# A graph layer with two edge walks: four late tiles a span in a ring of sixteen, rank by a maximum, squares and directions taken once between the walks

## The chip, the cores and the metric

The kernel runs on one core of one Trainium2 chip. The metric is the device time of one execution in microseconds (us), the median of several runs; less is better. PE is the matrix engine (TensorE), PEld its weight loads, DVE the vector engine, ACT the scalar engine, POOL the GpSimd engine, SP the engine that here only issues DMAs.

## The reference, cut to what matters

There are 12500 nodes with 128 features, and 200000 edges (src, dst, weight), in order of dst. The first layer, in short:

```
h = relu(x @ W_ft + b_ft);  pos = h[:, :3]
dpos = pos[src] - pos[dst]
dist = norm(dpos);  direction = dpos / (dist + 1e-8);  dir_sum = direction.sum()
transformed = h[src] @ W_conv + b_conv
for each of 4 views i:
    v    = factor * min(dist / max(dist), v_obs[i])
    aberr = sqrt(1 - v*v) / (1 + v * dir_sum)
    agg_i = segment_sum(transformed * aberr, dst)
```

The four sums are normalised over the nodes, go through two dense layers, and are added to x under a layer norm (x1). The second layer takes relu(x1 @ W.T + b) of the dst node of every edge, times weight / degree, summed by src; then a second layer norm. The second layer wants the edges grouped by src, so the first walk over the edges also writes a table of edges sorted by blocks of 256 src nodes.

## The kernel before, in words

A tile is 128 edges (one on each partition), a unit is TPU = 5 tiles, a span is two units, so 1280 edges. There are NG = 157 spans and NU = 314 units. The program is a row of stages, with a barrier of all engines between them; inside a stage each engine runs its own list of instructions, in order, and they meet at semaphores. The stages of the profile are these.

1. Node rows (about 0 to 110 us): `node_table` gets a row of 132 numbers for each node, the 128 of `transformed` and then the position.
2. **Walk 1** (about 130 to 1800 us), a loop over the spans. POOL gathers the src rows of the first EARLY = 7 tiles of the span by indirect DMA, one instruction a tile (L847), and SP stores them to `gathered4`. The last LATE = 3 tiles are "late": only the positions of their src nodes are needed here, and they are found without a gather. For these PE spreads the low part of each src number over the partitions (`spread_late`, L968), ACT turns it into a one-hot matrix by an Abs and a Relu (`find`, L900 and L904), PE picks the positions of every node with that low part (`pick_late`, L1017, three matmuls a tile), and DVE masks by the high part (L1111) and sums (L1125, a sum over 98 numbers that lie 3 apart). The dst positions come in the same way from a window of 56 nodes (`spread_slots` L958, two `find`, `pick_positions` L1005). DVE then subtracts (L1129, L1131), squares (L1134) and sums (L1136 into `dist`, L1137 into `dirs`). Beside it the edges are ranked: DVE marks the block of each edge (`mark`, L1094), PE counts the earlier edges of the same block (`count_earlier`, L977 and L981), DVE multiplies the counts by the marks, sums and keeps a running maximum (`rank`, L1144, L1147, L1149), makes a one-hot of the rank and two tables of values (L1150, L1156), PE sums these to records (`record`, L994), ACT takes them out of PSUM (`take`), DVE finds their place (`place`) and POOL scatters them (L859). The orders of the work of a span q are the functions `body` of each engine; for PE: `spread_slots` twice, `count_earlier`, `spread_late`, `record` of span q-1, `pick_positions`, `pick_late`. All the spreads share one PSUM tensor `pr`, so a spread waits until ACT's Abs has read the one before. ACT stages the indices of span q+1 when the gathered rows of span q-1 have landed, and then does the `find`s of span q; POOL's gather of span q waits for those indices, for the store of span q-2 and for DVE's `measured` of span q-2.
3. **Between the walks** (about 1804 to 1888 us): `dist` and `dirs` of all 1570 columns become the four rows `aberr`, in a chain on DVE with roots on ACT; POOL does two reductions over the partitions (the farthest distance; a flag).
4. **Walk 2** (about 1890 to 2590 us): for each span SP loads the 7 stored tiles, and POOL gathers the rows of the 3 late tiles from `node_table` (L1572) into the same buffer. The buffers form a ring of ALL = 4 spans; the gather waits for ACT's copy of the indices (`stage_late`, two spans ahead) and for the matmuls of the span four before. DVE makes a 0/1 matrix and three weighted ones for each unit (L1492, L1499), ACT the fourth (L1526), PE sums the ten tiles into PSUM (L1559), DVE adds to the running window (L1484), ACT shifts the window (L1538), SP stores it.
5. Statistics over the nodes, the dense layers, the second layer (about 2590 to 4587 us).

Of the kernel before, what the change touches and what calls it, by code (L numbers as in the profile page):

```python
# [4 lines left out]
P = 128  # L5
F = 128
VIEWS = 4
ROW = 132
TPU = 5
WIN = 56  # L10
# [4 lines left out]
LATE = 3  # L15
EARLY = 2 * TPU - LATE
# [85 lines left out]
def resnorm_gnn(nc, x, src, dst, edge_weight, W_ft, b_ft, W_conv, b_conv, velocity_factor,  # L102
# [29 lines left out]
    NOWHERE = float(P * BUCKET)  # L132
    assert ZERO_PART * ZERO_PARTS * P == REGIONS * REGION * 2 and CELL <= WIN and NT < P
# [17 lines left out]
    with top:  # L151
# [129 lines left out]
        def is_grouped():  # L281
            return nc.values_load(grouped_flag[0:1, 0:1], min_val=0, max_val=1) == 1

# [406 lines left out]
        with nc.If(is_sorted()):  # L690

            with ExitStack() as ctx:
# [3 lines left out]
                src_row = [tensor(ctx, f"w_src_row{h}", [P, EARLY, ROW]) for h in range(2)]  # L696
                slots = tensor(ctx, "w_slots", [P, SPT], BF16)
# [3 lines left out]
                grid_rest = tensor(ctx, "w_grid_rest", [P, NT, 3])  # L701
                grid_parts = tensor(ctx, "w_grid_parts", [P, 3, NT, 3], BF16)
                apart = tensor(ctx, "w_apart", [P, TPU * P], BF16)
                pick = [tensor(ctx, f"w_pick{a}", [WIN, TPU * P], BF16) for a in range(2)]
# [3 lines left out]
                tile_start_i = tensor(ctx, "w_tile_start_i", [P, NT, 3], I32)  # L708
                tile_start = tensor(ctx, "w_tile_start", [P, NT, 3])
# [15 lines left out]
                masked = tensor(ctx, "w_masked", [P, LATE, NT, 3])  # L725
                late_pos = tensor(ctx, "w_late_pos", [P, LATE, 3])
                dst_pos = tensor(ctx, "w_dst_pos", [P, SPT, 3])
                dpos = tensor(ctx, "w_dpos", [P, SPT, 3])
                square = tensor(ctx, "w_square", [P, SPT, 3])
# [3 lines left out]
                ranked = tensor(ctx, "w_ranked", [P, SPT, NB], BF16)  # L733
                slot_no = tensor(ctx, "w_slot_no", [P, SPT])
                slot_max = tensor(ctx, "w_slot_max", [P, SPT])
# [6 lines left out]
                pr = bank(ctx, "w_pr", [P, 1024])  # L742
                pg = [bank(ctx, f"w_pg{a}", [P, NT, 3]) for a in range(LATE)]
# [83 lines left out]
                def _(pool):  # L827
                    nc.gpsimd.iota(tile_start_i[:, :, :], [[P, NT], [0, 3]], base=0,
# [9 lines left out]
                                            channel_multiplier=-1).then_inc(consts_made, 1)  # L838

# [32 lines left out]
                def _(act):  # L872
# [7 lines left out]
                    def stage_slots(q):  # L880
                        if outside(q):
                            return
                        after(act, spread, 3 * q.c - 1)
                        nc.scalar.copy(slots[:, :], slot_b[:, tiles(q)]).then_inc(slots_ready, 1)

                    def stage_late(q):
                        if outside(q):
                            return
                        after(act, spread, 3 * q.c)
# [5 lines left out]
                    def find(q, n, to, rows_, width, free, free_at):  # L895

                        at = 3 * q.c + n
# [6 lines left out]
                        nc.scalar.activation(to[:, :], apart[0:rows_, 0:width], ACT.Relu,  # L904
                                             bias=one_c[0:rows_, 0:1], scale=-1.0).then_inc(pick_ready, 1)

# [25 lines left out]
                    def body(q):  # L932
                        stage_index(q.back(-1))
                        if not outside(q):
                            find(q, 0, pick[0], WIN, TPU * P, picked, q.c)
                            find(q, 1, pick[1], WIN, TPU * P, picked, q.c)
                        stage_slots(q.back(-1))
                        cast_hot(q)
                        if not outside(q):
                            find(q, 2, pick_lo, P, LATE * P, grid_picked, LATE * q.c)  # L940
# [12 lines left out]
                def _(pe):  # L953
                    def spread_slots(q, a):
                        pe.wait_ge(slots_ready, q.c + 1)
                        after(pe, seen, 3 * q.c + a)
                        for k in range(TPU):
                            last = nc.tensor.matmul(pr[0:WIN, k * P:(k + 1) * P],  # L958
                                                    slots[:, a * TPU + k:a * TPU + k + 1]
                                                    .to_broadcast([P, WIN]),  # L960
# [3 lines left out]
                    def spread_late(q):  # L964
                        pe.wait_ge(late_staged, q.c + 1)
                        pe.wait_ge(seen, 3 * q.c + 2)
# [32 lines left out]
                    def pick_positions(q):  # L999
                        pe.wait_ge(pick_ready, 3 * q.c + 2)  # L1000
                        pe.wait_ge(win_split, q.c + 1)
                        after(pe, measured, q.c)
                        for a in range(2):
                            for k in range(TPU):
                                last = nc.tensor.matmul(pd[:, a, k, :],  # L1005
                                                        pick[a][:, k * P:(k + 1) * P],
# [5 lines left out]
                    def pick_late(q):  # L1012
                        pe.wait_ge(pick_ready, 3 * q.c + 3)
                        after(pe, masked_ready, q.c)
                        for a in range(LATE):
                            for j in range(3):
                                last = nc.tensor.matmul(  # L1017
                                    pg[a][:, :, :].rearrange("p t c -> p (t c)"),
                                    pick_lo[:, a * P:(a + 1) * P],
                                    grid_parts[:, j, :, :].rearrange("p t c -> p (t c)"),  # L1020
# [19 lines left out]
                def _(dve):  # L1040
                    nc.vector.memset(zeros[:, :], 0.0).then_inc(zeros_ready, 1)
                    chain = Chain(dve, end_step)
                    for held, value in ((ones_b, 1.0), (one_c, 1.0), (slot_max, 0.0), (reached, 0.0), (start, 0.0),
# [5 lines left out]
                    dve.wait_ge(consts_made, 5)  # L1049
# [31 lines left out]
                    def split(chain, high, middle, low, rest, whole):  # L1081
# [6 lines left out]
                          grid_rest[:, :, :], pos_grid[:, :, :]).then_inc(grid_split, 1)  # L1088
# [1949 lines left out]
```

## Time and profile before

| what | value |
|---|---|
| runs | 4598.59, 4603.95, 4607.48 us; median 4603.95 |
| profiled execution, first to last instruction | 4587.1 us, 16.9 us under that median; for the execution itself no other time is given |
| busy, of the span | PE 76%, PEld 63%, DVE 81%, ACT 50%, POOL 67% |
| mean granted clock of TensorE | 0.899 |

The span is cut here by stage, since the stages have different limits. A share of busy time over the whole span says little; what counts is which engine runs without a gap in a stage, and what the others wait for. Durations and starts are in us from the start of the span, means in ns.

### The profile page before, as it was taken

How to read it: one execution, taken by the hardware profiler on the slowest of the kernel's cores; microseconds unless marked ns; L12 is line 12 of the kernel's file. 1: busy time of each engine (PE TensorE's matmuls, PEld its weight loads, DVE VectorE, ACT ScalarE, POOL GpSimd, SP SyncE). 2: the span in 40 equal slices, each digit the busy share in tenths (PEclk: the TensorE clock that was granted, in tenths of full speed). 3: DMA queues.
4: the chain of work that ended last, by engine and by line, in shares of the span. 5: the costliest groups of instructions: out<-in, count | busy, mean ns of one | idle time of the engine just before them, and what ended most of it. 6: DMA issues, size and time to landing. Idle time of an engine off the chain costs nothing. (4 is left out here: it accounts for less than half of the span.)

```text
span 4587.1 us, 106714 instructions
## 1 busy us (share of the span) xinstructions
PE 3470.5 (76%) x25519; PEld 2895.8 (63%) x25519; DVE 3716.1 (81%) x10412; ACT 2273.3 (50%) x5788; POOL 3084.3 (67%) x3150
## 2 busy tenths in 40 slices
PE   6477777777777774499889548859888888888888
PEld 4355555555555553488888437747777777777777
DVE  2888888888888888988888766658888888888887
ACT  3455555555555554477777324434444444444443
POOL 3577777777777775366677303657777777777775
PEclk9788888888888887799999879979999999999999
DMA  5333333333433333377777855542222222222222
GB/s 145 98 109 107 109 109 108 107 107 109 109 109 109 109 109 77 104 205 208 203 206 206 234 162 156 168 125 62 62 62 63 63 61 62 62 63 62 60 63 52
DMA packets 524577, 516.19 MB, mean 113 GB/s; under 512 B 292085, under 2 KB 422977, under 8 KB 524503
## 3 DMA queue, kind: packets, MB, share of 16 engines
q1 hardware_dynamic: 380662, 275.56, 21.2%
q0 software_dynamic: 100432, 205.17, 18.5%
q10 hardware_dynamic: 43409, 34.61, 2.4%
q8 instruction: 31, 0.51, 0.0%
q14 instruction: 43, 0.35, 0.0%
HBM read 345.17 MB, written 169.87 MB: 112 GB/s over the span
## 5 line engine op out<-in xcount | busy, mean ns | idle before, releaser
L2393 POOL DMA_INDIRECT edge_room<-h_table,g_at_dst x1176 | 1124.3, 956 | 370.5 <-issue 334.9
L847 POOL DMA_INDIRECT w_src_row<-node_table,w_at_src x1099 | 1105.2, 1006 | 339.4 <-issue 266.4
L1559 PE MATMUL w_pw<-w_weighed,w_row_in 128*128 128x224 f32 x3140 | 625.7, 356 | 170.1 <-ACT w_weighed L1526 107.7
L1559 PEld LDWEIGHTS w_pw<-w_weighed,w_row_in 128*128 128x128 f32 x3140 | 583.7, 190 | 212.0 <-issue 178.7
L1572 POOL DMA_INDIRECT w_row_in<-node_table,w_at_late x471 | 482.2, 1024 | 250.5 <-issue 195.3
L2503 PE MATMUL g_ps<-edge_room,g_same 128*128 128x129 f32 x4704 | 620.6, 280 | 0.0
L2503 PEld LDWEIGHTS g_ps<-edge_room,g_same 128*128 128x128 f32 x4704 | 582.6, 194 | 39.4 <-issue 7.7
L958 PE MATMUL w_pr<-ident_b,w_slots 128*56 128x128 bf16 x1570 | 167.1, 246 | 504.5 <-ACT w_apart L900 465.9
L2484 PE MATMUL g_pw<-g_held,g_pick 128*128 x1764 | 390.7, 331 | 201.9 <-DVE edge_room L2625 85.3
L2601 DVE TENSOR_SCALAR g_same<-g_iota_f,g_lo,g_record 128x256 f32<-128x256 f32 x1323 | 483.3, 420 | 0.0
L958 PEld LDWEIGHTS w_pr<-ident_b,w_slots 128*56 128x56 bf16 x1570 | 108.5, 118 | 569.8 <-ACT w_apart L900 486.0
L1526 ACT ACTIVATE w_weighed<-w_put,aberr_room 128x56 f32<-128x56 f32 x1570 | 398.4, 329 | 106.6 <-DVE w_put L1492 95.9
L2625 DVE TENSOR_REDUCE edge_room<-g_pw 128x128 f32<-128x384 f32 x588 | 321.1, 553 | 124.3 <-PE g_pw L2484 121.3
L1499 DVE TENSOR_TENSOR w_weighed<-w_put,aberr_room 128x280 f32<-128x280 f32 x942 | 367.9, 446 | 41.3
L994 PE MATMUL w_rec<-w_vals,w_hot_f 128*49 128x112 f32 x3140 | 399.6, 292 | 1.9 <-issue 1.9
L2410 ACT ACTIVATE src_lo<-g_iota_f,g_neg_lo 128x256 bf16<-128x256 f32 x588 | 249.1, 494 | 273.3 <-DVE g_result L2673 273.3
L994 PEld LDWEIGHTS w_rec<-w_vals,w_hot_f 128*49 128x49 f32 x3140 | 364.0, 145 | 27.5 <-issue 17.4
L2484 PEld LDWEIGHTS g_pw<-g_held,g_pick 128*128 128x128 bf16 x1764 | 171.9, 97 | 329.7 <-issue 282.5
L900 ACT ACTIVATE w_apart<-w_pr,w_neg_p 56x640 bf16<-56x640 f32 (+1 forms) x471 | 338.2, 718 | 51.5 <-PE w_pr L968 18.0
L877 ACT COPY w_at_src<-src_i 128x7 int32 (+1 forms) x157 | 30.9, 197 | 558.9 <-DMA w_src_row<-node_table,w_at_src 525.8
L2515 PE MATMUL g_ps<-edge_room,g_win_same 128*128 128x129 f32 x2352 | 294.6, 278 | 0.0
L981 PE MATMUL w_pf<-w_hot,w_ones_b 128*128 128x441 bf16 (+8 forms) x1413 | 287.2, 375 | 0.0
(331 smaller groups left out, 6813.8 us busy)
## 6 DMA issues: line engine op xcount, KB each, us to landing
gathered<-w_src_row SPq DMA_DIRECT2D x157, 462.0 KB
w_row_in<-gathered SPq DMA_DIRECT2D x157, 462.0 KB
aggT<-w_total SPq DMA_DIRECT2D x157, 224.0 KB
aggT<-w_zeros ACTq DMA_DIRECT2D x157, 159.5 KB
a_in<-aggT SPq DMA_DIRECT2D x50, 500.0 KB
a_again<-aggT SPq DMA_DIRECT2D x24, 1024.0 KB, 7.0
edge_room<-h_table,g_at_dst POOLq DMA_INDIRECT x1176, 2.5
w_src_row<-node_table,w_at_src POOLq DMA_INDIRECT x1099
```

The costliest lines, as they stand in the source:

```text
L847: pool.indirect_dma_start(src_row[q.h][:, k, :], None, node_table, bass.IndirectOffsetOnAxis(ap=at_src[q.h][:, k:k + 1], axis=0),).then_in ...
L900: nc.scalar.activation(apart[0:rows_, 0:width], pr[0:rows_, 0:width], ACT.Abs, bias=neg_p[0:rows_, 0:1]).then_inc(seen, 1)
L994: last = nc.tensor.matmul(rec[0:NB, :, :], hot_f[q.h][:, t, :], vals[q.h][:, :, t, :], start=(t == 0), stop=(t == SPT - 1))
L1499: last = nc.vector.tensor_tensor(weighed[b % 4][:, :, v, :], put[b % 4][:, :, :], aberr[:, v, here].unsqueeze(2).to_broadcast([P, TPU, WIN ...
L1526: last = nc.scalar.activation(weighed[b % 4][:, k, v, :], put[b % 4][:, k, :], ACT.Copy, scale=aberr[:, v, bass.ds(u * TPU + k, 1)])
L1559: last = nc.tensor.matmul(pw[b % 4][:, :, :], row_in[s][:, b % 2 * TPU + k, 0:F], weighed[b % 4][:, k, :, :], start=(k == 0), stop=(k == T ...
L1572: pool.indirect_dma_start(row_in[s][:, EARLY + a, :], None, node_table, bass.IndirectOffsetOnAxis(ap=at_late[s][:, a:a + 1], axis=0),).the ...
L2393: pool.indirect_dma_start(h_row[r][:, j, 0:F], None, h1_table, bass.IndirectOffsetOnAxis(ap=at_dst[r][:, j:j + 1], axis=0),).then_inc(rows ...
L2484: last = nc.tensor.matmul(pw[j % 2][:, :, :].rearrange("p s f -> p (s f)"), pick[e][:, j, i, :], held[:, bass.ds(tile + i, 1), :, :].rearr ...
L2503: last = nc.tensor.matmul(ps[q.h][t][:, :], same[r][:, j, t * P:(t + 1) * P], rows_of(q, r, j), start=(r == 0 and j == 0), stop=False, ski ...
L2601: last = nc.vector.tensor_scalar(same[r][:, j, :], iota_f[:, :], lo[r][:, j:j + 1], record[r][:, j, 1:2], ALU.is_equal, ALU.mult)
L2625: nc.vector.tensor_reduce(win_row[e][:, j, 0:F], pw[j % 2][:, :, :].rearrange("p s f -> p f s"), axis=AX.X, op=ALU.add).then_inc(reduced, 1)
```

## The change

It has four parts.

- LATE is 4 and EARLY 6: walk 1 gathers and stores six tiles a span; four are late.
- The late rows of walk 2 go into buffers of their own, a ring of RING = 16 spans, with one set of index tiles and semaphores for each. The gathers of the first 16 spans (64 instructions) move to POOL's list in the stage between the walks, with the two reductions put after 4 and after 12 of them. In walk 2 a gather waits for the matmuls of the span 16 before. The loops of walk 2 are unrolled over 16 spans instead of 4.
- The diagonal of the matrix that counts earlier edges becomes 4096, so that the rank is the maximum over the blocks; one reduction takes the place of a product and a sum, and the running maximum goes (all ranks are kept, and reduced once after the walk).
- `dpos` of all edges is kept. The squares (one ACT instruction), their sum and `dirs` (two DVE reductions of 4710 numbers to 1570) are taken once between the walks.

There are four PSUM banks `pg` instead of three, and `pr` has one bank instead of two. The ten slots are spread in sets of 4, 4 and 2 tiles, and the orders on PE and ACT change. The masks and the position grid are laid out so that the sum over 98 numbers reads neighbours.

```diff
-LATE = 3
+LATE = 4
+RING = 16
+                SETS = ((0, 4), (4, 4), (8, 2))
-                pr = bank(ctx, "w_pr", [P, 1024])
-                pg = [bank(ctx, f"w_pg{a}", [P, NT, 3]) for a in range(LATE)]
+                pr = bank(ctx, "w_pr", [P, 4 * P])
+                pg = [bank(ctx, f"w_pg{a}", [P, 3, NT]) for a in range(LATE)]
 # walk 1, ACT, body(q)
                         stage_index(q.back(-1))
-                            find(q, 0, pick[0], ...); find(q, 1, pick[1], ...)
-                        stage_slots(q.back(-1))
+                            find_slots(q, 0)
                         cast_hot(q)
+                            find_slots(q, 1); find_slots(q, 2)
+                        stage_slots(q.back(-1))
                             find(q, 3, pick_lo[:, :], P, LATE * P, grid_picked, LATE * q.c)
 # walk 1, PE, body(q)
                             spread_slots(q, 0)
+                            count_earlier(q)
                             spread_slots(q, 1)
-                            count_earlier(q)
-                            spread_late(q)
                         record(q.back(1))
+                            spread_slots(q, 2)
                             pick_positions(q)
+                            spread_late(q)
                             pick_late(q)
 # walk 1, DVE, rank(q)
-                        nc.vector.tensor_tensor(ranked[:, :, :], pf[:, :, :], hot[q.h][:, :, :], ALU.mult)
-                        chain.link(nc.vector.tensor_reduce(slot_no[:, :], ranked[:, :, :], op=ALU.add))
-                        nc.vector.tensor_tensor(slot_max[:, :], slot_max[:, :], slot_no[:, :], ALU.max)
+                        nc.vector.tensor_reduce(slot_no[:, tiles(q)], pf[:, :, :], axis=AX.X, op=ALU.max)
 # between the walks
+                nc.scalar.activation(squares[:, :, :], dpos[:, :, :], ACT.Square)
+                pool.wait_ge(late_staged, RING)
+                for s in range(RING):
+                    if s == 4:  # wait for far, reduce it over the partitions
+                    if s == 12: # wait for crowd, reduce it over the partitions
+                    gather_late(pool, s)          # LATE indirect DMAs into late_row[s]
+                for s in range(RING):
+                    nc.vector.tensor_copy(at_late[s][:, :], src_i[:, s * 2 * TPU + EARLY:(s + 1) * 2 * TPU])
+                nc.vector.tensor_reduce(dirs[:, :], dpos[:, :, :], axis=AX.X, op=ALU.add)
+                chain.link(nc.vector.tensor_reduce(dist[:, :], squares[:, :, :], axis=AX.X, op=ALU.add))
 # walk 2, ACT: indices of span g + RING, staged at span g
+                        act.wait_ge(late_in[s], 16 * LATE * (i + 1))
 # walk 2, POOL
-                        gate(pool, unit_summed, 2 * (g - ALL + 1), pool_passed)
+                            gate(pool, unit_summed, 2 * (RING * i + s + 1), pool_passed)
+                            gather_late(pool, s)
-                    rounds(pool, RR, serve, RLAST, ALL)
+                    rounds(pool, RR - 1, serve, RLAST, RING)
```

## Rows read from the trace of the kernel before

**Rows 1.** POOL's groups, 400 to 1600 us: name, count, busy us, mean ns, idle before
```profile
L847 POOL DMA_INDIRECT w_src_row<-node_table,w_at_src x801 | 803.7, 1003 | 244.1 <-issue 192.0 <-DMA sorted_table<-w_rec_sb,w_at_cell 30.8 <-DVE edge_room L1137 15.8
L859 POOL DMA_INDIRECT sorted_table<-w_rec_sb,w_at_cell x114 | 118.3, 1037 | 34.7 <-issue 30.2 <-DVE w_at_cell L1173 4.6
```

**Rows 2.** Waits, 400 to 1600 us: who waited for whom, us, times, longest
```profile
ACT w_at_src L877 <- DMA w_src_row<-node_table,w_at_src: 392.9, 114, 5.3
```

**Rows 3.** Timeline between the walks
```profile
1806.97 1.79 DVE L1363 TENSOR_REDUCE far<-edge_room 128x1 f32<-128x1570 f32 x1 [1.64 <-ACT edge_room L1336]
...
1809.67 9.97 DVE L1366 RECIPROCAL work<-work 128x1570 f32<-128x1570 f32 x1
...
1888.11 0.14 DVE L1409 TENSOR_SCALAR grouped_flag<-crowd_all 1x1 int32<-1x1 f32 x1
```

**Rows 4.** Timeline, the first and the last DVE instruction of walk 2's spans
```profile
1893.58 0.45 DVE L1492 TENSOR_TENSOR w_put<-count_f,edge_room 128x280 f32<-128x280 f32 x1
...
2587.90 0.39 DVE L1484 TENSOR_TENSOR w_total<-w_total,w_pw 128x224 f32 x1 [1.50 <-PE w_pw L1559]
```

**Rows 5.** POOL's group, 1930 to 2560 us, columns as in rows 1
```profile
L1572 POOL DMA_INDIRECT w_row_in<-node_table,w_at_late x431 | 441.4, 1024 | 189.4 <-issue 136.1 <-ACT w_at_late L1516 31.3 <-PE w_pw L1559 22.1
```

**Rows 6.** Busy time by stage: length; PE, PEld, DVE, ACT, POOL; clock
```profile
2000.00:2300.00 300.00, 271.42 (x1366) 252.67 (x1364) 263.21 (x681) 214.16 (x817) 207.99 (x205) 1.00 0.79 206
```

**Rows 7.** DVE in the timeline, one span of walk 1: start, us, instruction
```profile
1771.83 0.67 DVE L1094 TENSOR_TENSOR w_hot<-w_hi_iota,w_bucket 128x490 bf16<-128x490 bf16 x1
...
1773.14 1.38 DVE L1111 SCALAR_TENSOR_TENSOR w_masked<-w_tile_start,w_late_hi,w_pg 128x294 f32<-128x294 f32 x3
...
1774.73 1.32 DVE L1125 TENSOR_REDUCE w_late_pos<-w_masked 128x9 f32<-128x882 f32 x1
...
1776.18 0.18 DVE L1129 TENSOR_TENSOR w_dpos<-w_src_row,w_dst_pos 128x21 f32<-128x21 f32 x1
...
1777.01 0.66 DVE L1144 TENSOR_TENSOR w_ranked<-w_pf,w_hot 128x490 bf16<-128x490 f32 x1
...
1778.49 0.73 DVE L1150 TENSOR_TENSOR w_slot_hot<-count_f,w_slot_no 128x560 f32<-128x560 f32 x1
...
1781.21 0.67 DVE L1094 TENSOR_TENSOR w_hot<-w_hi_iota,w_bucket 128x490 bf16<-128x490 bf16 x1
```

**Rows 8.** PE and ACT in the timeline of the same span
```profile
1773.99 0.79 ACT L900 ACTIVATE w_apart<-w_pr,w_neg_p 56x640 bf16<-56x640 f32 x1
...
1774.83 0.46 PE L958 MATMUL w_pr<-ident_b,w_slots 128*56 128x128 bf16 x5 [2.34 <-ACT w_apart L900]
...
1775.22 0.38 PE L977 MATMUL w_pf<-w_hot,w_before_b 128*128 128x490 bf16 x1
...
1776.58 0.34 PE L968 MATMUL w_pr<-ident_b,w_late_lo 128*128 128x128 bf16 x3
...
1776.85 2.12 PE L994 MATMUL w_rec<-w_vals,w_hot_f 128*49 128x112 f32 x20
...
1777.88 0.57 ACT L900 ACTIVATE w_apart<-w_pr,w_neg_p 128x384 bf16<-128x384 f32 x1
...
1778.48 0.61 ACT L904 ACTIVATE w_pick_lo<-w_apart,w_one_c 128x384 bf16<-128x384 bf16 x1
...
1779.23 1.31 PE L1017 MATMUL w_pg<-w_grid_parts,w_pick_lo 128*128 128x294 bf16 x9
```

**Rows 9.** Half-microsecond windows: length, PE busy (count), granted clock, DMA share, GB/s
```profile
810.50:811.00 0.50, 0.00 (x0) 0.70 0.00 0
...
2749.50:2750.00 0.50, 0.00 (x0) 1.00 0.00 0
```

**Rows 10.** Timeline at the start of walk 1, a gather beside a wide DVE instruction
```profile
143.98 1.79 DVE L1066 SCALAR_TENSOR_TENSOR w_pair<-dst_i,src_i 128x1570 f32<-128x1570 int32 x1
144.37 2.23 POOL L847 DMA_INDIRECT w_src_row<-node_table,w_at_src  x1 [0.30 <-issue]
```

**Rows 11.** PE's timeline near 507 us, the clock at half
```profile
507.58 3.43 PE L994 MATMUL w_rec<-w_vals,w_hot_f 128*49 128x112 f32 x20
```

More of the change, by code:

```diff
@@ L882, in stage_slots @@
                             return
-                        after(act, spread, 3 * q.c - 1)
+                        after(act, spread, 4 * q.c - 1)
                         nc.scalar.copy(slots[:, :], slot_b[:, tiles(q)]).then_inc(slots_ready, 1)
@@ L888, in stage_late @@
                             return
-                        after(act, spread, 3 * q.c)
+                        after(act, spread, 4 * q.c)
                         after(act, masked_ready, q.c - 1)
@@ L903, in find, with find_slots @@
                         after(act, free, free_at)
-                        nc.scalar.activation(to[:, :], apart[0:rows_, 0:width], ACT.Relu,
+                        nc.scalar.activation(to, apart[0:rows_, 0:width], ACT.Relu,
                                              bias=one_c[0:rows_, 0:1], scale=-1.0).then_inc(pick_ready, 1)
+                    def find_slots(q, n):
+                        t, k = SETS[n]
+                        find(q, n, pick[:, t * P:(t + k) * P], WIN, k * P, picked, q.c)
                     def cast_hot(q):
@@ L953, in _, with spread_slots @@
                 def _(pe):
-                    def spread_slots(q, a):
+                    def spread_slots(q, n):
                         pe.wait_ge(slots_ready, q.c + 1)
-                        after(pe, seen, 3 * q.c + a)
-                        for k in range(TPU):
+                        after(pe, seen, 4 * q.c + n)
+                        t, m = SETS[n]
+                        for k in range(m):
                             last = nc.tensor.matmul(pr[0:WIN, k * P:(k + 1) * P],
-                                                    slots[:, a * TPU + k:a * TPU + k + 1]
-                                                    .to_broadcast([P, WIN]),
+                                                    slots[:, t + k:t + k + 1].to_broadcast([P, WIN]),
                                                     ident_b[:, :], start=True, stop=True)
@@ L1042, in _ @@
                     chain = Chain(dve, end_step)
-                    for held, value in ((ones_b, 1.0), (one_c, 1.0), (slot_max, 0.0), (reached, 0.0), (start, 0.0),
+                    for held, value in ((ones_b, 1.0), (one_c, 1.0), (reached, 0.0), (start, 0.0),
                                         (in_cell[0], 0.0), (in_cell[1], 0.0)):
@@ L1334, in _ @@
                     .rearrange("b (p j) w -> p b (j w)", p=P)).then_inc(pre_record_in, 16)
+                nc.scalar.activation(squares[:, :, :], dpos[:, :, :], ACT.Square)\
+                    .then_inc(dpos_squared, 1)
                 act.wait_ge(squares_ready, 1)
@@ L1514, in stage_late @@
                     def stage_late(g, i, s):
-                        after(act, late_in[s], 16 * LATE * i)
-                        nc.scalar.copy(at_late[s][:, :], src_i[:, bass.ds(g * (2 * TPU) + EARLY, LATE)])\
+                        act.wait_ge(late_in[s], 16 * LATE * (i + 1))
+                        nc.scalar.copy(at_late[s][:, :],
+                                       src_i[:, bass.ds((g + RING) * (2 * TPU) + EARLY, LATE)])\
                             .then_inc(late_staged[s], 1)
@@ L1702, in _ @@
                 def _(pool):
+                    for s in range(RING):
+                        pool.wait_ge(late_in[s], 16 * LATE)
                     def scatter(g):
@@ L1777, in _ @@
                         pool.wait_ge(a_stored[s], 16 * (NT // 2))
+        late_room.close()
+        walk_room.close()
         pre_rows = [tensor(top, f"pre_rows{j}", [P, NB, F + 1])[:, :, :] for j in range(EARLY_TILES - 1)]
```

206 lines of the change are left out of this document (105 added, 101 removed).

## The prediction

> **What bounds the kernel now.** I read the page's slices first for the stages, then the groups of each engine inside a stage, then the waits, then one span in the timeline.
>
> In walk 1 POOL never rests. Its gathers take 803.7 busy plus 244.1 of gaps for 801 of them, so 1.308 us each, and its scatters (118.3 + 34.7) / 114 = 1.342 [rows 1]. Seven gathers and one scatter are 10.50 us a span, and 157 spans 1648 us, which is the length of the stage. The gaps are nearly all "issue", 0.3 us an instruction: POOL waits for nobody. ACT does wait, 3.4 us a span, for gathered rows to land [rows 2], and PE waits for ACT behind it. So the walk goes at POOL's pace.
>
> Between the walks DVE is a chain: from the reduction of the farthest distance to the flag 81 us pass, much of it in reciprocals of 9.97 [rows 3]. POOL is nearly idle there.
>
> Walk 2 takes 2587.90 + 0.39 - 1893.58 = 694.7 us, 4.42 a span [rows 4]. There three gathers of 1.024 + 0.30 are 3.97, and POOL has some time left, as it waits for ACT's index copies and for PE [rows 5]. DVE (263 of 300 us) and PE (271) are the full ones [rows 6].
>
> **The change part by part.** The profiled span is 4587.1 and the median of the runs 4603.95, 16.9 more; I keep that difference and add the sum to the median.
>
> *Walk 1, POOL.* A gather goes: 6 x 1.308 + 1.342 = 9.19 us a span. If nothing else binds, the walk is 1.31 x 157 = 206 us shorter. So I look for what is late next.
>
> *Walk 1, DVE.* At the end of the walk, where DVE has no gap, mark to mark takes 1781.21 - 1771.83 = 9.38 [rows 7]. A fourth mask adds 1.38 / 3 = 0.46. The sum over the masks reads 1176 numbers instead of 882; at the rate of a contiguous reduction (1.79 for 1570 [rows 3]) that is 1.34 against 1.32, at the old rate 1.76; I take +0.05, since the numbers are neighbours now (bounds 0 and 0.44). From the first subtraction to the rank 0.83 pass, of which two subtractions and one wait remain, 0.25: -0.58. From the rank's product to the one-hot 1.48 pass, of which one reduction remains, 0.69, if a maximum out of PSUM costs what the product out of PSUM does: -0.79. Sum 8.52. DVE is not the bound, but it is near.
>
> *Walk 1, PE and ACT.* Here is the step that I think decides. The new order makes one ring of both engines, since `spread_late` now stands behind `pick_positions`, which stands behind the last set of slots, which stands behind `record`, and `pick_late` ends the round. From [rows 8], at full clock: `pick_late` 12/9 x 1.31 = 1.75; spread of 4 tiles 4/5 x 0.39 = 0.31; count 1776.58 - 1775.22 = 1.36; second spread 0.31; record and positions 1779.23 - 1776.85 = 2.38; spread of 2 tiles 0.18; late spread 4/3 x 0.34 = 0.45. That is 6.74 on PE. ACT's part: Abs takes 0.57 at 384 columns and 0.79 at 640, so 0.46 at 256 and 0.68 at 512; Relu likewise 0.50 and 0.72; Abs and Relu of the two-tile set and of the late set, 2.36. Six handoffs at 0.05 (Abs ended at 1774.78, the spread began at 1774.83) are 0.3. The round is 9.40 us. With each instruction let run to its end before the next it would be 9.8. Before, this ring was shorter and hidden, as the late spread, its Abs and its Relu ran beside count and record.
>
> So POOL wants 9.19, the PE-ACT ring 9.40 to 9.8, DVE 8.5 plus what it waits for ACT at `place`. Three chains so close, with gathers that vary, cost a little each; I take 9.6. Walk 1: (9.6 - 10.50) x 157 = -141 us. Bounds: -206 at POOL's pace, -80 at 9.99.
>
> *The clock in walk 1.* In this walk PE stood still for 3 us in each span, and the granted clock fell to 1.2 GHz near the end of that ([rows 9], the first line). The gaps of the new ring are 1.0 and 1.5 us; after a gap of 1.85 us in the dense stage the clock was still 2.4 GHz (the second line). So I count full clock, and the ring above is priced at it.
>
> *Between the walks.* DVE gets 16 small copies (0.1 each, bounds 0.06 and 0.3), and two reductions of 4710 numbers at 1.07 ns and 0.15 fixed, which is what 1.79 for 1570 gives as an estimate: 2 x 5.1. Together +12 us on DVE's chain. The square on ACT (4710 numbers, about 4.1 us by its 1570-wide activations' pace) lies beside the copies and the first reduction. POOL gets 64 gathers, 64 x 1.31 = 84 us, plus two reductions over the partitions, from about 2 us after the start. DVE's chain is then some 96 us, so POOL is just hidden. The farthest distance is wanted about 30 us in; 16 gathers before it take 21. Bounds of the stage: +10 and +78 (next paragraph).
>
> What speaks against this: a gather beside a two-input DVE instruction of 1.79 us took 2.23 us [rows 10], and about 35 of DVE's 96 us are such instructions or scalar ones of 1 us. If all 64 gathers took 2.23 + 0.30, POOL would need 162 us and the stage would be 66 longer than DVE's chain. I take no such loss, since most of DVE's time there is reciprocals and reductions, for which no row shows a gather beside it. The Trainium skill, GPSIMD Engine Reference, section 1 (Specifications), says that the SBUF interfaces are shared with VectorE, with contention for DVE instructions in a 2-port mode or with two SBUF inputs. By that rule the reciprocals, with one input, are harmless unless they run in such a mode; the trace agrees for the two-input case, and shows nothing for the other.
>
> *Walk 2.* 141 spans x 4 = 564 gathers remain in the walk. At 1.024 busy plus 0.30 they are 1.32 each, 5.3 us a span, against 4.42 for the span before. Now POOL binds, and the ring of 16 only delays that. Length: the first gather can start when span 0 is summed, two spans' time or 9 us in; 564 x 1.32 = 744; landing and the last sums 4. That makes 757, +63 us. Bounds: walk 1's 1.308 gives +56; if all gaps in [rows 5] stay, 1.464, it is +144. I take the near one, as the waits for ACT and PE in that row go with the ring. POOL's new wait for unit sums 16 spans back is never late; ACT's new wait for late rows in front of its products is late by as much as POOL is, and holds up PE only, which needs those rows anyway. The longer loop bodies I cost at nothing: no row shows a stall that grows with them.
>
> *The rest.* One more mask on POOL and one more line on DVE before walk 1, each a fraction of a microsecond: +1. The ring's semaphores are cleared behind a barrier after walk 2: +2, estimated from the 5.3 us between the flag and the first product of walk 2 [rows 3, 4], which hold a barrier and other work (bounds 0 and 5).
>
> Sum: -141 + 12 + 63 + 3 = -63, so 4604 - 63 = 4541 us.
>
> **The rivals.**
>
> *A, POOL still paces walk 1.* For it: it has no gap now, and the ring's terms are modelled matmul ends. Against: the ring's plain sum is already longer. At 9.19 the walk gives 206: 4604 - 206 + 78 = 4476.
>
> *B, the clock falls in walk 1.* For it: it falls in each span now, and a record then takes 3.43 instead of 2.12, 1.62 times [rows 11, 8]. Against: the shorter gaps. If some 3 us of each round (`pick_late`, a spread, part of the count) run at half clock, the ring is 1.9 longer, 11.5; walk 1 is then 157 us longer than now, and the time 4839. It turns into a loss when the ring passes 10.0.
>
> *C, the gathers between the walks are stretched* by DVE's wide instructions, as in [rows 10], all of them: +66, so 4607. Half of them: about 4565.
>
> *D, slower: walk 2 pays more than walk 1 saves.* One mechanism: POOL's pitch in walk 2 stays at 1.464 with every gap that it has now. For it: the gathers are a little longer there than in walk 1, 1.024 against 1.003. Against: the named waits go. Then walk 2 is +144, and the time 4622. It decides from a pitch of 1.43 on.
>
> **How the numbers follow.** Chances: forecast 0.56 (its own range 4505 to 4585, walk 1 at 9.4 to 9.85), A 0.18, B 0.08, C 0.08, D 0.10. The range takes in A and reaches D: 4470 to 4625, and leaves out B and the ends of the others. About 0.2%, 9 us, is what a measurement can tell from no change. The forecast and A are faster but for its upper tail, C in part: 0.78 faster; 0.06 the same; 0.16 slower, from B, D and tails.
>
> **What would show it.** Right: walk 1 at 9.4 to 9.85 us a span, its clock near 1.00, ACT no longer waiting for gathered rows at L877's copy but for PE's spreads, and PE for the late Relu; walk 2 at about 757 us with PE waiting for late gathers and POOL without waits; DVE's chain between the walks about 96 us, POOL done before it. Wrong: POOL without gaps in walk 1 (A), a mean clock under 0.9 there (B), POOL still gathering when the flag is set (C), walk 2 above 800 (D), or walk 2 below 700, which would say that gathers get faster when DVE is less busy.

## The result: slower by 2.7%, and the profile after

| | before | after |
|---|---|---|
| median | 4601.27 us (4596.41 to 4607.48, 4 runs) | 4726.99 us (4717.85 to 4730.79, 4 runs) |
| ratio | | 1.027, 95% interval 1.025 to 1.029 |
| profiled span | 4587.1 | 4729.2 |
| mean granted clock | 0.899 | 0.887 |

The forecast was 4541, the range ended at 4625. By stage, from the two profiled executions (walk 1 from its first Abs to the first instruction of the next stage; walk 2 from the first put to the end of the last add):

| stage | before | after | difference | forecast |
|---|---|---|---|---|
| walk 1 | 1651.6 | 1694.0 | +42 | -141 |
| between the walks | 89.6 | 114.1 | +24.5 | +12 |
| walk 2 | 694.7 | 763.4 | +69 | +63 |
| the rest | | | +6.5 | +3 |

Nearly all of the miss lies in walk 1.

**Walk 1.** POOL's groups of the changed kernel, 400 to 1600 us (line, count, busy, mean ns, idle before), then the waits of the same stretch and its busy time by engine with the granted clock behind it:

```profile
L856 POOL DMA_INDIRECT w_src_row<-node_table,w_at_src x672 | 714.1, 1063 | 351.0 <-issue 178.6 <-DVE dpos L1149 156.8 <-DVE w_at_cell L1183 15.5
L868 POOL DMA_INDIRECT sorted_table<-w_rec_sb,w_at_cell x112 | 102.2, 913 | 34.1 <-issue 34.1
```
```profile
ACT w_apart L909 <- PE w_pr L974: 370.7, 268, 3.2
...
PE w_pg L1033 <- ACT w_pick_lo L913: 171.8, 112, 1.5
POOL w_src_row L856 <- DVE dpos L1149: 156.8, 90, 3.3
```
```profile
400.00:1600.00 1200.00, 904.76 (x7382) 631.91 (x7379) 902.40 (x2238) 714.32 (x1791) 815.18 (x784) 0.82 0.33 94
```

A round is the walk's work on one span. 672 / 6 = 112 rounds in 1200 us are 10.71 each, where [rows 1] had 801 / 7 = 114.4, 10.49. The gaps of POOL are no longer only "issue" as there: it now waits 1.4 us a round for `dpos`. ACT's wait for gathered rows [rows 2] is gone; ACT waits for PE and PE for ACT. So the ring of PE and ACT does pace the walk, as forecast. But it takes 10.7 and not 9.4 to 9.8, and the granted clock is 0.82 of 2.4 GHz. PE in the timeline, one round:

```profile
902.32 0.63 PE L974 MATMUL w_pr<-ident_b,w_slots 128*56 128x128 bf16 x4
902.88 0.57 PE L992 MATMUL w_pf<-w_hot,w_before_b 128*128 128x490 bf16 x1
...
904.36 0.41 PE L974 MATMUL w_pr<-ident_b,w_slots 128*56 128x128 bf16 x4
904.60 2.08 PE L1009 MATMUL w_rec<-w_vals,w_hot_f 128*49 128x112 f32 x20
906.51 0.28 PE L974 MATMUL w_pr<-ident_b,w_slots 128*56 128x128 bf16 x2
907.89 0.40 PE L1021 MATMUL w_pd<-w_win_parts,w_pick 56*128 56x9 bf16 x10 [1.10 <-ACT w_pick L913]
908.23 0.40 PE L983 MATMUL w_pr<-ident_b,w_late_lo 128*128 128x128 bf16 x4
910.16 3.12 PE L1033 MATMUL w_pg<-w_grid_parts,w_pick_lo 128*128 128x294 bf16 x12 [1.53 <-ACT w_pick_lo L913]
913.21 0.54 PE L974 MATMUL w_pr<-ident_b,w_slots 128*56 128x128 bf16 x4
```

The order and the two gaps are those of the forecast (1.10 and 1.53 against "1.0 and 1.5"). What differs is `pick_late`: 3.12 us for 12 matmuls, against [rows 8] 1.31 for 9, so 1.75. Windows over the same gap (length; busy PE, PEld, DVE, ACT, POOL; clock) show why:

```profile
908.50:909.00 0.50, 0.12 (x3) 0.00 (x0) 0.50 (x2) 0.34 (x1) 0.33 (x1) 1.00 0.00 0
909.00:909.50 0.50, 0.00 (x0) 0.00 (x0) 0.50 (x1) 0.47 (x2) 0.36 (x1) 1.00 0.07 2
909.50:910.00 0.50, 0.00 (x0) 0.00 (x0) 0.02 (x1) 0.50 (x1) 0.50 (x1) 1.00 0.51 135
910.00:910.50 0.50, 0.34 (x2) 0.25 (x3) 0.00 (x0) 0.50 (x6) 0.34 (x1) 0.62 0.04 1
910.50:911.00 0.50, 0.50 (x4) 0.31 (x3) 0.14 (x1) 0.22 (x3) 0.36 (x1) 0.50 0.46 159
...
913.00:913.50 0.50, 0.50 (x5) 0.29 (x4) 0.50 (x2) 0.00 (x0) 0.33 (x1) 0.50 0.00 0
913.50:914.00 0.50, 0.50 (x6) 0.29 (x4) 0.50 (x3) 0.21 (x1) 0.50 (x1) 0.97 0.58 135
```

The clock goes from 2.4 to 1.2 GHz just as the second gap ends, and is back at 913.5. The matmuls in between, `pick_late` and the spread behind it, are the ones that end the ring.

**Between the walks.** DVE, then POOL, in the timeline of the changed kernel:

```profile
1845.22 1.23 DVE L1382 COPY at_late<-src_i 128x4 int32<-128x4 int32 x16 [3.78 <-PEq L165]
1846.36 5.05 DVE L1385 TENSOR_REDUCE edge_room<-dpos 128x1570 f32<-128x4710 f32 x1
...
1856.80 0.98 DVE L1391 TENSOR_SCALAR edge_room<-edge_room 128x1570 f32<-128x1570 f32 x1
...
1878.04 1.79 DVE L1412 TENSOR_TENSOR work<-speed,edge_room 128x1570 f32<-128x1570 f32 x1
1879.87 0.98 DVE L1414 TENSOR_SCALAR work<-work 128x1570 f32<-128x1570 f32 x1
1880.88 9.96 DVE L1415 RECIPROCAL work<-work 128x1570 f32<-128x1570 f32 x1
...
1940.87 0.14 DVE L1440 TENSOR_SCALAR grouped_flag<-crowd_all 1x1 int32<-1x1 f32 x1
1955.63 3.63 DVE L1505 MEMSET w_total<- 128x896 f32 x4 [14.62 <-PEq L165]
1959.29 0.45 DVE L1525 TENSOR_TENSOR w_put<-count_f,edge_room 128x280 f32<-128x280 f32 x1
```
```profile
1856.75 1.15 POOL L1310 DMA_INDIRECT late_row<-node_table,at_late  x1 [0.30 <-issue]
...
1866.26 0.94 POOL L1310 DMA_INDIRECT late_row<-node_table,at_late  x1 [0.30 <-issue]
1873.16 1.00 POOL L1369 PARTITION_ALL_REDUCE far_all<-far  x1 [5.96 <-issue]
...
1878.31 2.65 POOL L1310 DMA_INDIRECT late_row<-node_table,at_late  x1 [0.30 <-issue]
1881.27 0.94 POOL L1310 DMA_INDIRECT late_row<-node_table,at_late  x1 [0.30 <-issue]
...
1947.93 0.94 POOL L1310 DMA_INDIRECT late_row<-node_table,at_late  x1 [0.30 <-issue]
```

DVE's chain to the flag, which answers to [rows 3], takes 95.8 us; 96 was forecast. POOL was to be done before it. It gathers until 1948.87, 8 us past the flag, and DVE then stands 14.6 us before walk 2, where it stood 1.7 before the change. A gather takes 0.94 beside a reciprocal. The one at 1878.31 takes 2.65: it ends at 1880.96, when the two-input instruction and the one-input one behind it are both over. A one-input instruction by itself is enough: the gather at 1856.75 takes 1.15 and ends 0.12 after the TENSOR_SCALAR beside it. Of the 64 gathers 12 are longer than 1.0, by 14 us together, and all 12 lie beside a TENSOR_SCALAR or a two-input instruction; 6 more POOL stood before its reduction, in a row that names no releaser.

**Walk 2** (POOL's group, 2050 to 2450 us, and the last add; they answer to [rows 5] and [rows 4]):

```profile
L1310 POOL DMA_INDIRECT late_row<-node_table,at_late x303 | 307.8, 1016 | 92.3 <-issue 90.5 <-PE w_pw L1596 1.8
```
```profile
2722.33 0.39 DVE L1517 TENSOR_TENSOR w_total<-w_total,w_pw 128x224 f32 x1 [8.45 <-PE w_pw L1596]
```

400.1 / 303 = 1.32 a gather and no wait: POOL is full, and the walk takes 763 us, with 757 forecast.

### The profile page after: what moved, and what is told of

It reads as the page before. It is cut to its first block and busy times, and to the rows that moved or that the text cites. A ratio compares the mean times of both kernels' runs of the same rounds, so it can differ in the third digit from the quotient of the medians.

```text
span 4729.2 us, 106550 instructions
## 1 busy us (share of the span) xinstructions
PE 3600.1 (76%) x26147; PEld 2940.5 (62%) x26147; DVE 3621.7 (77%) x9802; ACT 2371.6 (50%) x6087; POOL 3128.8 (66%) x3151
## 5 line engine op out<-in xcount | busy, mean ns | idle before, releaser
L856 POOL DMA_INDIRECT w_src_row<-node_table,w_at_src x942 | 1003.5, 1065 | 496.7 <-issue 249.9
L1310 POOL DMA_INDIRECT late_row<-node_table,at_late x628 | 648.1, 1032 | 216.1 <-issue 184.1
L909 ACT ACTIVATE w_apart<-w_pr,w_neg_p 56x512 bf16<-56x512 f32 (+1 forms) x628 | 395.4, 630 | 660.0 <-PE w_pr L974 535.9
L1033 PE MATMUL w_pg<-w_grid_parts,w_pick_lo 128*128 128x294 bf16 x1884 | 446.5, 418 | 240.8 <-ACT w_pick_lo L913 240.8
L1596 PE MATMUL w_pw<-w_weighed,w_row_in 128*128 128x224 f32 x1884 | 409.8, 369 | 216.1 <-ACT w_weighed L1561 162.2
L1596 PEld LDWEIGHTS w_pw<-w_weighed,w_row_in 128*128 128x128 f32 x1884 | 360.8, 197 | 254.8 <-issue 179.1
L1033 PEld LDWEIGHTS w_pg<-w_grid_parts,w_pick_lo 128*128 128x128 bf16 x1884 | 238.6, 134 | 393.7 <-ACT w_pick_lo L913 267.8
L1009 PE MATMUL w_rec<-w_vals,w_hot_f 128*49 128x112 f32 x3140 | 326.6, 259 | 0.0
L913 ACT ACTIVATE w_pick<-w_apart,w_one_c 56x512 bf16<-56x512 bf16 (+1 forms) x471 | 306.3, 650 | 15.4
L1596 PE MATMUL w_pw<-w_weighed,late_row 128*128 128x224 f32 x1256 | 274.1, 363 | 18.9 <-DMA late_row<-node_table,at_late 18.7
```

What stands on the lines that cost most here:

```text
L856: pool.indirect_dma_start(src_row[q.h][:, k, :], None, node_table, bass.IndirectOffsetOnAxis(ap=at_src[q.h][:, k:k + 1], axis=0),).then_in ...
L909: nc.scalar.activation(apart[0:rows_, 0:width], pr[0:rows_, 0:width], ACT.Abs, bias=neg_p[0:rows_, 0:1]).then_inc(seen, 1)
L1009: last = nc.tensor.matmul(rec[0:NB, :, :], hot_f[q.h][:, t, :], vals[q.h][:, :, t, :], start=(t == 0), stop=(t == SPT - 1))
L1033: last = nc.tensor.matmul(pg[a][:, :, :].rearrange("p c t -> p (c t)"), pick_lo[:, a * P:(a + 1) * P], grid_parts[:, j, :, :].rearrange("p ...
L1310: pool.indirect_dma_start(late_row[s][:, a, :], None, node_table, bass.IndirectOffsetOnAxis(ap=at_late[s][:, a:a + 1], axis=0),).then_inc( ...
L1596: last = nc.tensor.matmul(pw[b % 4][:, :, :], row, weighed[b % 4][:, k, :, :], start=(k == 0), stop=(k == TPU - 1))
```

## The experiments

Each run stands against the kernel before on the same chip, and chips differ (its median there was 4596 to 4621), so times are given as ratios. A round, in us, is 1200 over the number of rounds in POOL's gathers from 400 to 1600 us, as above; clock is that of the same stretch; the stage between the walks and walk 2 are as above, in us.

| run | what | ratio (95%) | round | clock | between | walk 2 |
|---|---|---|---|---|---|---|
| | before | 1 | 10.49 | 0.83 | 89.6 | 694.7 |
| | after | 1.027 (1.025 to 1.029) | 10.71 | 0.82 | 114.1 | 763.4 |
| e1 | both gaps filled | 0.992 (0.990 to 0.994) | 9.81 | 0.93 | 114.1 | 763.6 |
| e6 | first gap filled | 1.007 (1.006 to 1.009) | 10.24 | 0.87 | 114.1 | 762.6 |
| e7 | second gap filled | 1.007 (1.005 to 1.009) | 10.24 | 0.87 | 114.1 | 761.6 |
| e2 | two calls exchanged | 0.978 (0.975 to 0.980) | 9.38 | 0.89 | 114.1 | 764.7 |
| e8 | exchanged and filled | 0.972 (0.971 to 0.974) | 9.28 | 1.00 | 114.1 | 767.8 |
| e10 | e8, DVE's old work back | 0.991 (0.989 to 0.993) | 9.69 | 1.00 | 114.1 | 759.7 |
| e9 | before, gap filled | 1.006 (1.005 to 1.008) | 10.62 | 0.90 | 89.6 | 704.4 |
| e3 | three late units | 1.013 (1.011 to 1.015) | 10.58 | 0.86 | 100.8 | 760.5 |
| e5 | three, ring of 8 | 1.011 (1.009 to 1.013) | 10.61 | 0.86 | 100.3 | 735.2 |
| e4 | ring of 8 | 1.028 (1.026 to 1.030) | 10.70 | 0.82 | 100.6 | 802.0 |

**e1, both gaps filled.**

```diff
+                    def fill(q, n):
+                        after(pe, masked_ready, q.c)
+                        to = pg[0][:, :, :].rearrange("p c t -> p (c t)")[:, 0:P]
+                        for _ in range(n):
+                            nc.tensor.matmul(to, ident_b[:, :], ident_b[:, :], start=True, stop=True)
 ...
+                            fill(q, 8)
                             pick_positions(q)
                             spread_late(q)
+                            fill(q, 10)
                             pick_late(q)
```

> The changed kernel with eight idle 128x128 matmuls of TensorE in each walk-1 round ahead of pick_positions and ten ahead of pick_late, into the bank pg[0] that pick_late overwrites; they stand in the two gaps (1.10 and 1.53 us) in which TensorE waits for Abs and Relu. Theory (the clock): these gaps let TensorE fall to half clock, which costs 12 matmuls of pick_late 3.12 instead of some 1.75 us, and the spread and count behind them another 0.3 to 0.6; with the gaps filled the granted clock of walk 1 goes to about 1.00, a round falls from 10.7 to 9.2 to 9.7 us (POOL alone wants 6 x 1.308 + 1.342 = 9.19), so 4727 - 158 x (1.0 to 1.5) = 4490 to 4570. Rival (the chain through ACT and DVE is long at any clock, and the slow matmuls stand beside it): the clock rises and the round stays within 0.2 us of 10.7, 4695 to 4735.

PE in the timeline, two rounds, from one `pick_positions` (L1021) to the next:

```profile
893.71 0.40 PE L1021 MATMUL w_pd<-w_win_parts,w_pick 56*128 56x9 bf16 x10 [0.55 <-ACT w_pick L913]
...
895.97 3.12 PE L1033 MATMUL w_pg<-w_grid_parts,w_pick_lo 128*128 128x294 bf16 x12 [0.97 <-ACT w_pick_lo L913]
...
904.29 0.40 PE L1021 MATMUL w_pd<-w_win_parts,w_pick 56*128 56x9 bf16 x10 [0.55 <-ACT w_pick L913]
904.62 0.40 PE L983 MATMUL w_pr<-ident_b,w_late_lo 128*128 128x128 bf16 x4
904.86 0.72 PE L1044 MATMUL w_pg<-ident_b 128*128 128x128 bf16 x10
906.55 1.69 PE L1033 MATMUL w_pg<-w_grid_parts,w_pick_lo 128*128 128x294 bf16 x12 [0.97 <-ACT w_pick_lo L913]
...
913.34 0.40 PE L1021 MATMUL w_pd<-w_win_parts,w_pick 56*128 56x9 bf16 x10 [0.55 <-ACT w_pick L913]
```

Work was only added, 1.3 us of it a round, and the walk is 143 us shorter (1550.6 against 1694.0). The theory holds in the main, and its rival is out. Its clock was to be about 1.00 and is 0.93; its round was to be 9.2 to 9.7 and is 9.81; the ratio of 0.992 is at the end of its range (4570 to 4601 is 0.993). The lines show why: 9.81 is a mean of two kinds of round. In the second one shown the clock stays up, `pick_late` takes 1.69, and from one `pick_positions` to the next 9.05 us pass; in the first the clock still falls, `pick_late` takes 3.12, and it is 10.58. From 400 to 1600 us of this trace 76 rounds are of the one kind, 9.35 on the mean, and 45 of the other, 10.60.

**e6 and e7, one gap each.** The same `fill`; the first line added is e6's, the second e7's.

```diff
+                            fill(q, 8)      # e6 alone
                             pick_positions(q)
                             spread_late(q)
+                            fill(q, 10)     # e7 alone
                             pick_late(q)
```

> The changed kernel with idle matmuls in the first of the two gaps alone (eight ahead of pick_positions). With both filled a round is 9.76 us, without 10.7. Theory: the clock falls on the two gaps with little work between them; one filled gap leaves some 0.5 us of gap, 0.8 us of work, then 1.53 us of gap, and the clock falls less often: a round of 9.9 to 10.4, ratio to before 0.995 to 1.015. Rival (the second gap of 1.53 us alone decides): no gain, 10.6 to 10.8 and ratio 1.024 to 1.03.

> The changed kernel with idle matmuls in the second of the two gaps alone (ten ahead of pick_late; 0.9 us of the 1.53 stay a gap, behind one of 1.10). Theory (the two gaps together): a round of 9.8 to 10.2, ratio to before 0.993 to 1.01. Rival A (the second gap alone decides): all of the gain, 9.7 to 9.8 and ratio 0.990 to 0.994. Rival B (the first decides): no gain, 1.024 to 1.03.

Both give half of it: 10.24 each, to 10.71 with none and 9.81 with both (the 9.76 above is 1200 over POOL's 123 scatters). Neither gap decides alone. e7's round lies just past the 10.2 that was expected, its ratio of 1.007 inside its range; both of its rivals are out. A round of e7 in which the clock still fell, with gaps of 1.10 and 0.98:

```profile
904.53 0.40 PE L1021 MATMUL w_pd<-w_win_parts,w_pick 56*128 56x9 bf16 x10 [1.10 <-ACT w_pick L913]
...
906.80 2.65 PE L1033 MATMUL w_pg<-w_grid_parts,w_pick_lo 128*128 128x294 bf16 x12 [0.98 <-ACT w_pick_lo L913]
```

**e2, the order.**

```diff
+                            spread_late(q)
                             pick_positions(q)
-                            spread_late(q)
                             pick_late(q)
```

> The changed kernel with one pair of calls exchanged: spread_late ahead of pick_positions, so that Abs on the late units runs on ACT right behind Relu of the third set while TensorE does pick_positions; no work is added. Theory: TensorE's ring with ACT paces walk 1, so the round loses what no longer stands in line, 0.40 (positions) + 0.40 (spread_late) = 0.8 us even at the clock that it has (10.7 - 0.8 = 9.9: 4727 - 126 = 4600), and as the two gaps become about 0.5 and 1.1 us the clock may stay up as well, down to POOL's 9.2 to 9.4 (4490 to 4530); taken 4550. Rival (ACT's or DVE's own work, or POOL's gathers, pace the walk): no change, 4710 to 4735.

Two lines exchanged are worth nearly 5% (0.978 to 1.027) and make the changed kernel faster than before. With the late spread ahead, ACT's Abs and Relu on it run beside `pick_positions`. The round is 9.38, inside the range given for a clock that stays up, though it does not quite (0.89); the ratio of 0.978 is that of 4500. Order and clock can be told apart: the 49 rounds of this trace in which the clock stays up take 8.62 on the mean, 0.73 less than those of e1, so the order alone gives nearly the 0.8 expected of it. A `pick_late` of this run shows that some clock is left to win:

```profile
902.15 2.55 PE L1033 MATMUL w_pg<-w_grid_parts,w_pick_lo 128*128 128x294 bf16 x12 [1.13 <-ACT w_pick_lo L913]
```

**e8, both.**

```diff
+                            fill(q, 4)
+                            spread_late(q)
                             pick_positions(q)
-                            spread_late(q)
+                            fill(q, 10)
                             pick_late(q)
```

> The changed kernel with spread_late ahead of pick_positions (as in the run before, 9.38 us a round at a granted clock of 0.89 and a ratio of 0.978) and idle matmuls in its gaps: four ahead of spread_late, ten ahead of pick_late. Theory (POOL paces walk 1 now, its gathers without a wait take 6 x 1.308 + 1.342 = 9.19; the clock still costs 0.2): a round of 9.2 to 9.3, ratio 0.971 to 0.976. Rival (POOL is at its end at 9.38): no change, 0.976 to 0.980.

```profile
400.00:1600.00 1200.00, 985.11 (x10376) 749.97 (x10376) 1051.66 (x2604) 822.69 (x2072) 909.65 (x908) 1.00 0.40 109
```
```profile
L856 POOL DMA_INDIRECT w_src_row<-node_table,w_at_src x776 | 782.9, 1009 | 245.4 <-issue 188.7 <-DMA sorted_table<-w_rec_sb,w_at_cell 25.6 <-DMA gathered<-w_src_row 17.1
```

As expected: the clock is full, POOL's waits are again mostly for issue, and the whole walk takes 1452.9 us, 9.25 a span. This is the fastest version, at 0.972.

**e9, the control**, in the kernel before (here `fill` writes to `pf`):

```diff
                             spread_slots(q, 0)
+                            fill(q, 20)
                             spread_slots(q, 1)
```

> The kernel before with twenty idle 128x128 matmuls of TensorE in each walk-1 round, ahead of its second spread_slots, where TensorE waits 2.7 to 3.5 us (into the bank pf, which count_earlier overwrites). Its granted clock is 0.83 in walk 1, as low as in the changed kernel. Theory: there POOL paces the walk at 10.5 us a span and TensorE only waits less or more, so the clock rises to above 0.93 and the time stays, ratio 0.998 to 1.003. Rival (a low clock costs time wherever it shows): the walk shortens by 0.3 us a round or more, ratio below 0.990.

```profile
400.00:1600.00 1200.00, 918.32 (x9234) 711.35 (x9232) 981.68 (x2707) 641.78 (x1579) 924.65 (x904) 0.90 0.40 107
```

The clock rises from 0.83 to 0.90, less than expected, and nothing is won: the low clock cost nothing that shows where POOL paced. The run is even slower, 0.6%, outside the expected range. Its gathers take 1032 ns against 1003 [rows 1]; why, no run here tells. Of the 29 us between the two profiled executions 23 lie in walk 1 and 10 in walk 2, which the edit does not touch.

**e10, what the maximum and the moved squares are worth.** e8, with idle copies of the five operations that the change took from DVE in the walk:

```diff
+                        nc.vector.tensor_tensor(idle_out[:, :, :], idle_in[:, :, :], idle_in[:, :, :], ALU.mult)
+                        for n in range(2):
+                            nc.vector.tensor_reduce(idle_one[:, n, :], idle_in[:, :, :], axis=AX.X, op=ALU.add)
 ...
+                        nc.vector.tensor_tensor(idle_rank[:, :, :], pf[:, :, :], hot[q.h][:, :, :], ALU.mult)
+                        nc.vector.tensor_tensor(idle_one[:, 2, :], idle_in[:, :, 0], idle_in[:, :, 1], ALU.max)
```

> The reordered and filled kernel (ratio to before 0.972, 9.2 us a round, DVE busy 88% of it) with idle copies of the five VectorE operations that the change took out of the walk put back in: a 128x490 product of pf and hot, a 128x10 maximum, a 128x30 product and two 128x30 reduces, 0.67 + 0.17 + 0.19 + 2 x 0.18 = 1.40 us a round. Its output is that of the kernel; the copies go to tiles that nothing reads. Theory: DVE then wants 8.06 + 1.40 = 9.46 us and its waits on top, so it paces the walk at 9.6 to 10.0: ratio 0.986 to 1.000; the maximum and the moved squares are what makes four late units pay. Rival (DVE has room beside POOL's gathers): a round below 9.4, ratio below 0.980.

A round takes 9.69, and DVE is 91% busy (1096.92 of 1200 us). These two parts are worth about 1.9% once TensorE no longer stands in front of them. That DVE then paces the walk is not shown, though the number came out as expected. POOL's group:

```profile
L860 POOL DMA_INDIRECT w_src_row<-node_table,w_at_src x743 | 779.5, 1049 | 246.5 <-issue 195.0 <-DVE dpos L1167 36.5 <-DVE w_at_cell L1205 12.2
```

POOL still waits mostly for issue and only 0.3 us a round for `dpos`, but its own instructions are longer: gathers 1049 ns against 1009 in e8, scatters 1110 against 960. That is 6 x 0.040 + 0.150 = 0.39 of the 0.41 us by which the round grew. Whether DVE's added instructions stretch them, no run here separates.

**e3 and e5, three late units; e4, a ring of 8.** In e4 and e5 the reduction of the flag stands ahead of the last two spans of the ring; `apart` keeps its width in e3 and e5.

```diff
-LATE = 4
+LATE = 3      # e3, e5
-RING = 16
+RING = 8      # e4, e5
```

> The changed kernel with three late units a span again (LATE = 3); the ring of 16 spans, the rank by a maximum, and the squares and directions between the walks stay. Theory: with three, POOL has 7 x 1.308 + 1.342 = 10.5 us a span in walk 1 and paces it as before, walk 2 is back at 4.42 us a span, and only the stage between the walks stays longer (48 gathers instead of none: +12 to +24): 4601 + 12 to 24 = 4613 to 4625, with a TensorE clock in walk 1 that costs nothing. So the loss of the change is that of the fourth late unit. Rival A (the ring and its long loop, or the three sets of the spread, cost by themselves): above 4660. Rival B (the rank and the squares were worth something to a walk that POOL paces): below 4590.

> The changed kernel with three late units a span and a ring of 8 spans. With three and a ring of 16, walk 2 took 760 us (first put to last add) although POOL had to serve only 141 x 3 x 1.32 = 558 us in it, and its rows show 66 packets of the instruction queue q14 in 400 us; with a ring of 8 (four late units) there are none. Theory (the loop body of 16 spans is fetched again in every turn, and that costs 0.42 us a span): walk 2 returns to 4.42 us a span, 695 to 702 us, and the time to 4682 - 62 = 4620 (4610 to 4630; 0.997 to 1.002 of before). Rival (walk 2 is slower with the ring for another reason, as the row gathers that now run 16 or 8 spans ahead of the sums and meet the other transfers): walk 2 stays above 740, time above 4660.

> The changed kernel with a ring of 8 spans instead of 16 (the gate reduce ahead of the last two of the 8). Theory: POOL paces walk 2 at four gathers of 1.32 = 5.28 us a span, so 8 spans more in it cost 8 x 5.28 = 42 us, and the 32 gathers between the walks end ahead of the flag, which gives back about 13: 4727 + 29 = 4756 (4745 to 4770). Rival (walk 2 is long because its loop body became four times as long, 16 spans instead of 4, and instructions come late): the shorter loop makes walk 2 no longer or shorter, 4690 to 4720.

e3's theory missed: it stands for 1.003 to 1.005, and 1.013 is just where rival A begins (4660 to 4601). Walk 1 and the stage between are near what the theory has (10.58 a round, +11), but walk 2 takes 760 with a POOL that has room, which is rival A's account. Its DMA queues from 2050 to 2450 us, where before and the runs with a ring of 8 have the first two queues alone, and one line of its waits (who waited for what: us, times, longest):

```profile
q1 hardware_dynamic: 54584, 57.05, 56.0%
q0 software_dynamic: 7764, 16.42, 19.8%
q14 instruction: 66, 0.54, 0.4%
```
```profile
DVE w_put L1525 <- issue: 27.2, 5, 6.2
```

These five stops of DVE, 5.1 to 6.2 us each, come 76 to 81 us apart, once in 16 spans, that is once in a turn of the loop. With a ring and a body of 8 (e5) packets and stops are gone (that line has 2.8 us, none longer than 0.3) and walk 2 is 25 us shorter, 735. So neither the theory (695) nor the rival (above 740) holds: about 25 of the 66 us went with the packets, 40 remain. (e9's walk 2, which has before's code, took 704 on its chip and not 695, so both may be 10 smaller.) Ring and loop body were shortened together; the stops speak for the body, but the two are not separated. In e5 they lie in single stalls; PE in the timeline, one span of 20 matmuls and the first 14 of the next, without a wait for late rows:

```profile
2208.35 2.89 PE L1596 MATMUL w_pw<-w_weighed,w_row_in 128*128 128x224 f32 x14 [0.77 <-DVE w_weighed L1532]
2211.07 1.30 PE L1596 MATMUL w_pw<-w_weighed,late_row 128*128 128x224 f32 x6
2214.95 4.57 PE L1596 MATMUL w_pw<-w_weighed,w_row_in 128*128 128x224 f32 x14 [2.58 <-DVE w_weighed L1532]
```

After a gap of 2.58 the same 14 matmuls take 4.57, at half clock. What makes these gaps stays open.

e4 by stages is as expected: walk 2 +39 (42), the stage between -13.5 (-13). Its ratio, 1.028, is not clear of the 1.027 of a ring of 16, though 0.6% more was to be seen; the two were timed on different chips, and by ratio this is not settled.

## Why the prediction was wrong, point by point

**The step that failed** is "The clock in walk 1": "So I count full clock, and the ring above is priced at it." The gaps had been foreseen to 0.1 us. The price was judged from the longest of them, by one row in which the clock stayed up after 1.85 us [rows 9]. That row follows dense work; here two gaps stand with 0.8 us of matmuls between them, in every round, and the clock fell in each: `pick_late` took 3.12 where 1.75 was priced. The ring itself was right: 9.40 + (3.12 - 1.75) = 10.77, against 10.71 measured, and e1's rounds at full clock take 9.35. With the gaps filled (e1) the walk is 143 us shorter, and that is the least that the clock cost, since it still falls in 45 of e1's 121 rounds. At 9.35 in every round it would be (10.71 - 9.35) x 157 = 214 us shorter, an estimate from e1's rounds; so the clock is enough for all of the 183 us missed there.

**The bound** was named rightly: POOL at 9.19, the ring above it, DVE below. e8 shows 9.25 a span when the ring is out of the way, e10 a longer round when DVE's old work is back.

**Rival B** happened, with a chance of 0.08 and a price of 11.5 us a round; the round is 10.7, as half clock covers `pick_late` and a little behind it, some 1.75 us of full-clock work and not 3. It was to become a loss above 10.0, and did.

**What was not looked for:** that the new order itself put 0.8 us more than needed in line. The forecast took the order of the change as given and summed it; e2 shows that the late spread had no reason to stand behind `pick_positions`, and that at full clock a round is 0.73 us shorter without it there.

**Between the walks**: DVE's 96 was right (95.8). "POOL is just hidden" was not: rival C in part, 12.5 us instead of 66. With 48 or 32 gathers (e3, e4) the stage is 100 to 101. The Trainium skill, GPSIMD Engine Reference, section 1 (Specifications), has it that the two engines contend for DVE instructions with two SBUF inputs or in a 2-port mode. The trace agrees for two inputs ([rows 10], and 2.65 across the two-input instruction and the short one-input one) and shows no contention with the reciprocal (0.94); a TENSOR_SCALAR with one input stretches a gather too (1.15), and in which mode it runs no row says. By the Trainium skill, SBUF — State Buffer, section "SBUF: two separate sides", the shared ports are locked for a whole instruction; the gather that ended 0.11 us after the second of the two agrees.

**Walk 2**: 757 forecast, 763 measured, POOL's pitch 1.32 as taken; rival D is out. But "the longer loop bodies I cost at nothing" had no row for it, and what it left out was hidden: with POOL relieved (e3) the walk takes 760 all the same, with a stop of DVE in every turn of the loop. e5 gives 25 us for ring and body together; the rest stays open. Two bounds met at one number, so the right sum was not a proof of its working.

## What to carry to other kernels

When a change moves the bound from another engine onto TensorE, price its matmuls at the clock that its new pattern of waits will get, by a row with the same pattern and not by the longest single gap; the low clock that cost nothing before (e9) is then on the path. Walk the new ring once for each pair of neighbours in its order and ask whether the second needs the first: here that was two lines and 5%. And where a stage comes out as forecast, relieve its bound once to see whether it is the only one.

## What the runs showed of the hardware that was not expected

Eighteen idle matmuls a round, 1.3 us of work, made a walk 0.9 us a round shorter (e1). A loop body of 16 spans brought 66 instruction packets in 400 us and a stop of DVE of 5 to 6 us in every turn (e3), where bodies of 4 and 8 spans brought neither in the same stretch. An indirect gather, 0.94 us beside a reciprocal, took 1.15 beside one TENSOR_SCALAR with a single input, and 2.65 across a two-input instruction and such a TENSOR_SCALAR.
